# A recurrent pair loop: two steps per turn of TensorE's inner loop, one projection per group, and the split of the state on GpSimd

**Profile.** The page is one execution under the profiler, slowest core; times in us unless marked ns, Lnnn a source line. Parts: engine busy times, 40 slices in busy tenths (PEclk is TensorE's granted clock), DMA queues, the critical chain, the costliest instruction groups (busy, mean ns, idle before and its releaser), DMA issues.

```text
span 8971.7 us, 1050872 instructions
## 1 busy us (share of the span) xinstructions
PE 8283.6 (92%) x472080; PEld 7582.6 (85%) x472080; DVE 5908.8 (66%) x34722; ACT 4568.0 (51%) x26367; POOL 1071.9 (12%) x4362
## 2 busy tenths in 40 slices
PE   6999999999999999999999999999999999999998
PEld 5888888888888888888888888888888888888887
DVE  4666666666666666666666666666666666666665
ACT  3555555555555555555555555555555555555554
POOL 1111111111111111111111111111111111111110
PEclk8999999999999999999999999999999999999999
DMA  1000000000000000000000000000000000000000
GB/s 64 10 11 11 10 10 11 12 10 10 11 12 10 10 11 12 10 10 11 12 10 10 11 12 10 10 10 12 10 10 10 13 10 10 10 13 10 10 10 8
DMA packets 133303, 104.84 MB, mean 12 GB/s; under 512 B 14976, under 2 KB 132096, under 8 KB 132096
## 3 DMA queue, kind: packets, MB, share of 16 engines
q1 hardware_dynamic: 133248, 104.20, 3.8%
HBM read 62.20 MB, written 41.94 MB: 12 GB/s over the span
## 4 chain that ended last, share of the span: by engine, by line
PE 92%; issue 7%; DVE 1%; ACT 0%; DMA 0%; SPq 0%; DVEq 0%; ACTq 0%; POOL 0%
PE ps_c L453 27%; PE ps_r L453 23%; PE ps_z L430 20%; PE ps_l L441 16%; PE ps_mid L419 6%; PE ps_proj L419 2%; DVE ps_c L628 0%; PE ps_proj L502 0%; DVE l_T L624 0%; DMA rnn_h<-w_rnn_h 0%; ACT scan_add L866 0%; ACT rnn_hist L828 0%; DVE l_pre L677 0%; DVE l_parts L695 0%; DVE rnn_h L662 0%
## 5 line engine op out<-in xcount | busy, mean ns | idle before, releaser
L453 PE MATMUL ps_c<-c_h,rh 128*2 128x64 f32 x131072 | 2209.7, 219 | 0.3 <-issue 0.3
L453 PEld LDWEIGHTS ps_c<-c_h,rh 128*2 128x2 f32 x131072 | 2037.8, 85 | 14.3 <-issue 0.5
L849 ACT ACTIVATE r_tanh<-ps_r 128x4 f32<-128x4 f32 x4096 | 711.7, 174 | 2500.0 <-DVE ps_r L628 2423.2
L628 DVE STREAM_TRANSPOSE ps_r<-ps_r 128x64 f32<-128x64 f32 x4096 | 1087.2, 265 | 1341.9 <-PE ps_r L453 1217.4
L441 PE MATMUL ps_l<-rnn_h_parts,l_parts 128*6 128x128 bf16 x98304 | 1763.8, 220 | 48.8 <-DVE l_parts L695 42.6
L628 DVE STREAM_TRANSPOSE ps_c<-ps_c 128x64 f32<-128x64 f32 x5118 | 1352.4, 264 | 680.3 <-PE ps_c L453 651.5
L453 PEld LDWEIGHTS ps_r<-r_h,h_odd 128*2 128x2 f32 x65536 | 918.0, 85 | 830.6 <-issue 469.6
L453 PE MATMUL ps_r<-r_h,h_odd 128*2 128x64 f32 x65536 | 1103.5, 219 | 547.4 <-issue 539.2
L441 PEld LDWEIGHTS ps_l<-rnn_h_parts,l_parts 128*6 128x6 bf16 x98304 | 1488.3, 86 | 57.3 <-ACT ps_l L788 48.5
L453 PE MATMUL ps_r<-r_h,h_even 128*2 128x64 f32 x65536 | 1109.3, 219 | 14.7 <-DVE h_even L776 8.8
L430 PE MATMUL ps_z<-z_h,h_odd 128*2 128x128 f32 x32768 | 1088.5, 273 | 0.0
(11 more groups left out here) (87 smaller groups left out, 9165.5 us busy)
## 6 DMA issues: line engine op xcount, KB each, us to landing
gates_spill<-gates_rows SPq DMA_DIRECT2D x128, 192.0 KB, 1.9
gates_seeds<-gates_spill SPq DMA_DIRECT2D x512, 48.0 KB
x_next<-xT SPq DMA_DIRECT2D x128, 64.0 KB, 1.7
x_mid<-xT SPq DMA_DIRECT2D x128, 64.0 KB, 1.7
rnn_spill<-rnn_rows SPq DMA_DIRECT2D x128, 64.0 KB, 1.5
rnn_seeds<-rnn_spill SPq DMA_DIRECT2D x512, 16.0 KB
y_out<-y SPq DMA_DIRECT2D x128, 64.0 KB, 1.6
rcz_x<-w_rc_x SPq DMA_DIRECT2D x1, 2048.0 KB, 9.2
```

The lines of the kernel that those rows point to most:

```text
L453: last = nc.tensor.matmul(pair[QUAD * j:QUAD * j + B, n, at:at + W], stationary(k), w[:, k, P * j + W * n:P * j + W * (n + 1)], start=Fals ...
L628: nc.vector.transpose(pieces[n].rearrange("p k r -> p (k r)"), pair[:, n, at:at + W]).then_inc(T_done[n], inc)
L849: nc.scalar.activation(r_tanh[:, k, :], r_T[n][:, :, 0:B], ACT.Tanh, scale=-0.5).then_inc(r_tanh_done[n], 1)
```

**Old kernel.**

| what | value |
|---|---|
| time, median of three runs | 8982.6 us |
| profiled execution, its own time | 8973.57 us |
| its span in the profile | 8971.7 us |
| mean granted TensorE clock | 0.995 of full speed |
| TensorE matmul busy | 8283.6 us (92%), 472,080 instructions |
| VectorE busy | 5908.8 us (66%), 34,722 instructions |
| ScalarE busy | 4568.0 us (51%), 26,367 instructions |
| GpSimd busy | 1071.9 us (12%), 4,362 instructions |
| chain that ended last | PE 92%, issue 7%, DVE 1% |

**Computes.**

```python
# RNN:          h = tanh(h @ Wh + x_t @ Wx + b)                    x = x + h
# attention:    w = softmax over the 2 sequences of <cond, x_s> / sqrt(512)   x = x + x * w
# dense:        x = x + tanh(x @ W_ih.T + cond @ W_hh.T + biases)
# GRU, with a propagation after every fourth step:
def step(h, inp):
    z = sigmoid([x_t, h] @ Wz + bz)
    r = sigmoid([x_t, h] @ Wr + br)
    h_cand = tanh([x_t, r * h] @ Wh + bh)
    h_new = (1 - z) * h + z * h_cand
    h_next = tanh(h_new @ Wp + bp) if prop else h_new
    return h_next, h_new                                            # x = x + h_new
```

**Change tried.** TensorE: the inner loop runs over the step count itself, two turns per group, and holds only two steps; the propagation and one choice among four pieces (softmax logits, mid, all gates, RNN input) follow it. Before, the softmax logits stood after the first pair of the chunk, mid after the first group, and the gates were cut into two halves after the second and third. GpSimd: it takes over the split of the RNN's state from VectorE, and its program is written step by step, with the chunk's work placed at steps. VectorE's and ScalarE's pieces of that work move to later steps (the logits from step 2 to 4, the reciprocal from 3 to 5, mid's transpose from 5 to 8, its tanh from 6 to 9, the exponent from 2 to 4).

```diff
@@ GpSimd @@
+            def split(i, u):
+                t = STEPS * i + u
+                pool.wait_ge(l_high_done, t + 1)
+                pool.wait_ge(l_tanh_done, t + 1)
+                for tile in (l_rest[:, :, :], l_parts[:, :, 1, :]):
+                    last = tt(tile, rnn_hist[:, :, B * (u % STEPS):B * (u % STEPS + 1)], l_parts[:, :, 0, :], ALU.subtract)
+                last.then_inc(l_rest_done, 1)
+                pool.wait_ge(l_rest_done, t + 1)
+                if rnn_runs(i, u + 1):
+                    pool.wait_ge(l_seeded, t + 2)
+                tt(l_parts[:, :, 2, :], l_rest[:, :, :], l_parts[:, :, 1, :], ALU.subtract).then_inc(l_ready, 1)
...
+                for u in range(STEPS):
+                    if gru and u > 0:
+                        output(i, u - 1)
+                    if mid and u == 5:
+                        pool.wait_ge(expd_done, i)
+                        tt(denom[:, :], by_step(expd[:, :])[:, :, 0], by_step(expd[:, :])[:, :, 1], ALU.add).then_inc(denom_done, 1)
+                    if rnn_behind(i, u):
+                        split(i, u - 1)
+                    if mid and u == 0:
...
@@ TensorE @@
-            def project_gates(i, tiles):
-                if tiles[0] == 0:
-                    pe.wait_ge(x3_new_done, i)
-                last = product(ps_mid, ROWS, lambda k: x3_new[:, k, :], lambda k, j: rcz_x[:, k, j, :], 3 * P, tiles)
-                if tiles[-1] == KT - 1:
-                    last.then_inc(gates_in_product, 1)
+            def project_gates(i):
+                pe.wait_ge(x3_new_done, i)
+                product(ps_mid, ROWS, lambda k: x3_new[:, k, :], lambda k, j: rcz_x[:, k, j, :], 3 * P).then_inc(gates_in_product, 1)
...
             with nc.Fori(LAG, CHUNKS, engines=[pe.engine], head_slot={pe.engine: 0}) as i:
                 with nc.Fori(0, GROUPS, engines=[pe.engine]) as q:
-                    with nc.Fori(0, PROP // 2, engines=[pe.engine]) as v:
-                        t = STEPS * i + PROP * q + 2 * v
+
+                    behind = STEPS * i + (PROP * q + 2 - STEPS * LAG)
+                    with nc.Fori(behind, behind + PROP, 2, engines=[pe.engine]) as t:
                         for u in range(2):
-                            step(True, True, t + u, t + u - STEPS * LAG, u)
-                        with pe.If(v < 1):
-                            with pe.If(q < 1):
-                                softmax_logits(i)
+                            step(True, True, t + (u - 2 + STEPS * LAG), t + (u - 2), u)
+                    propagation(behind + (PROP - 3))
+                    with pe.If(q < 2):
+                        with pe.If(q < 1):
+                            softmax_logits(i)
+                        with pe.Else():
+                            project_mid(i)
+                    with pe.Else():
+                        with pe.If(q < 3):
+                            project_gates(i)
+                        with pe.Else():
+                            with pe.If(i < CHUNKS - 2):
+                                project_rnn_input(i + 2)
                             with pe.Else():
                                 pe.nop()
-                        with pe.Else():
-                            propagation(STEPS * i + PROP * q + PROP - 1 - STEPS * LAG)
-                            with pe.If(q < 2):
-                                with pe.If(q < 1):
-                                    projections(i, 0)
-                                with pe.Else():
-                                    projections(i, 1)
...
@@ VectorE @@
                         if rnn_behind(i, u):
                             rnn_T(i, u - 1)
                             if not gru:
                                 rnn_pre(i, u - 1)
-                                rnn_rest(i, u - 1)
-                                rnn_low(i, u - 1)
...
-                        if rnn_behind(i, u):
-                            rnn_rest(i, u - 1)
 
                         dve.wait_ge(z_product, t + 1)
                         transposed(flat(z_T[:, :, :]), ps_z).then_inc(z_T_done, 1)
-                        if rnn_behind(i, u):
-                            rnn_low(i, u - 1)
...
```

More of the change, by code:

```diff
@@ L350, in iteration, with by_step @@
+            def by_step(tile):
+                return tile.rearrange("p (t b) -> p t b", b=B)
             def iteration(i):
                 rnn, mid, gru, proj = running(i)
[L352 to L367, removed]
@@ L369, in iteration @@
                 if gru:
                     after(pool, stored, 16 * (i - LAG))
[L372 to L403, removed]
+                for u in range(STEPS):
[7 more added lines that the diff above has]
+                    if mid and u == 0:
+                        pool.wait_ge(x_mid_loaded, 16 * i)
+                        tt(x1[:, :, :], x_mid[:, :, :], rnn_hist[:, :, :], ALU.add).then_inc(x1_done, 1)
+                    if mid and u == 1:
+                        pool.wait_ge(x1_done, i)
+                        for k in range(KT):
+                            last = tt(by_step(qx[:, k, :]), by_step(x1[:, k, :]), cond[:, k, :].unsqueeze(1).to_broadcast([P, STEPS, B]), ALU.mult)
+                        last.then_inc(qx_done, 1)
+                    if mid and u == 2:
+                        pool.wait_ge(qx_done, i)
+                        tt(qx_half[:, :, :], qx[:, 0:2, :], qx[:, 2:4, :], ALU.add).then_inc(qx_half_done, 1)
+                        pool.wait_ge(qx_half_done, i)
+                        tt(qx_sum[:, :], qx_half[:, 0, :], qx_half[:, 1, :], ALU.add).then_inc(qx_sum_done, 1)
+                    if mid and u == 4:
+                        pool.wait_ge(top_done, i)
+                        tt(by_step(shifted[:, :]), by_step(logit[:, :]), top[:, :].unsqueeze(2).to_broadcast([P, STEPS, B]),
+                           ALU.subtract).then_inc(shifted_done, 1)
+                    if mid and u == 5:
+                        pool.wait_ge(inv_done, i)
+                        tt(by_step(weight[:, :]), by_step(expd[:, :]), inv[:, :].unsqueeze(2).to_broadcast([P, STEPS, B]),
+                           ALU.mult).then_inc(weight_done, 1)
+                        pool.wait_ge(weight_done, i)
+                        tt(weight1[:, :], weight[:, :], ones[:, :], ALU.add).then_inc(weight1_done, 1)
+                        pool.wait_ge(weight1_done, i)
+                        tt(x2[:, :, :], x1[:, :, :], weight1[:, :].unsqueeze(1).to_broadcast([P, KT, ROWS]), ALU.mult).then_inc(x2_done, 1)
+                    if mid and u == 8:
+                        pool.wait_ge(mid_T_done, i)
+                        for k in range(KT):
+                            last = tt(by_step(mid_pre[:, k, :]), by_step(mid_T[:, k, :]),
+                                      h_term[:, k, :].unsqueeze(1).to_broadcast([P, STEPS, B]), ALU.add)
+                        last.then_inc(mid_pre_done, 1)
+                    if mid and u == 9:
+                        pool.wait_ge(mid_tanh_done, i)
+                        tt(x3_new[:, :, :], x2[:, :, :], mid_tanh[:, :, :], ALU.add).then_inc(x3_new_done, 1)
@@ L404, in iteration @@
                 if gru:
+                    output(i, STEPS - 1)
                     pool.wait_ge(y_ready, STEPS * (i - LAG + 1))
@@ L534, in propagation @@
                                early=((0, 0), (1, 0)))
[L536 to L540, removed]
             for i in range(LAG):
@@ L546, in _ @@
                     step(True, False, STEPS * i + u, None, u)
-                    if i > 0 and u == 1:
+                    if i > 0 and u == 3:
                         softmax_logits(i)
[L549 to L553, removed]
+                    if i > 0 and u == 7:
+                        project_mid(i)
+                    if i > 0 and u == 11:
+                        project_gates(i)
+                    if u == 15:
+                        project_rnn_input(i + 2)
             pe.wait_ge(r_seeded, 1)
@@ L587, in _ @@
             with nc.Fori(CHUNKS, CHUNKS + LAG, engines=[pe.engine], head_slot={pe.engine: 0}) as i:
                 with nc.Fori(0, GROUPS, engines=[pe.engine]) as q:
-                    with nc.Fori(0, PROP // 2, engines=[pe.engine]) as v:
-                        t = STEPS * i + PROP * q + 2 * v
+                    behind = STEPS * i + (PROP * q + 2 - STEPS * LAG)
+                    with nc.Fori(behind, behind + PROP, 2, engines=[pe.engine]) as t:
                         for u in range(2):
[L592 to L597, removed]
-                        with pe.Else():
[L599 to L610, removed]
-                                with pe.Else():
-                                    pe.nop()
@@ new lines, in _ @@
+                            step(False, True, None, t + (u - 2), u)
+                    with pe.If(STEPS * i + PROP * q < STEPS * (CHUNKS + LAG) - PROP):
+                        propagation(behind + (PROP - 3))
+                    with pe.Else():
+                        pe.nop()
```

(34 more changed lines are left out.)

**Forecast.** TensorE was taken to bound the kernel, its idle time being its own instruction stream. 181 us saved, 101 us given back and 20 us returned made 100 us net: 8883 us, range 8785 to 8990 us.

**After the run.** New time over old: 0.9605, so faster.

| | before | after |
|---|---|---|
| median time | 8986.0 us (8972.6 to 8993.0, 4 runs) | 8630.3 us (8622.0 to 8636.3, 4 runs) |
| ratio | 1 | 0.9605, 95% interval 0.9589 to 0.9622 |
| span of the profiled execution | 8971.7 us | 8634.5 us |
| matmul busy on TensorE | 8283.6 us (92%) | 8298.3 us (96%) |
| VectorE / GpSimd busy | 5908.8 / 1071.9 us | 5485.2 / 2221.8 us |

The kernel is 3.95% faster, 356 us, where 100 us had been forecast. TensorE's busy time hardly moved; the time came out of its idle time.

A forecast was written before the change was run, and what follows sets the result against it.

The forecast's parts named there:

- What bounds the kernel: Whole kernel: TensorE, busy 92% of the span, bounds it; nearly all the rest is waiting for its own instruction stream, 541.2 us.
- What stays of the gap: TensorE's steady loop, between pairs of steps: 0.45 of 0.81 us idle stays, so 504 x 0.36 = 181 us saved.
- The step number: TensorE's inner loop: most address arithmetic ahead of the first wait goes, counted with the choices in the 181 us saved.
- What is given back: TensorE's group ends, one projection per group: 0.8 us more idle per chunk, 101 us lost; loop exits may return 20 us.
- The split on GpSimd: RNN state split moved from VectorE: done 0.79 us after ScalarE's tanh, which just fits before ps_l's weight load.
- The feared loss of 0.1 us on every step: Rival: GpSimd's split 0.1 us late in each of 2,016 steps, costing 200 us, 9085 us; chance of slower 0.16.
- the first term: Saving at the boundary between pairs in TensorE's inner loop: 504 x 0.36 = 181 us.
- the second: Loss at TensorE's group ends from one projection per group: 101 us, with perhaps 20 us returned at the loop's exit.

**Why the prediction was right in kind and wrong in size.**

The main cause of the 356 us is that the choices were taken out of TensorE's inner loop. Before the change, from the start of the RNN's product to the start of the next GRU product took 1.66 us between the two pairs of a group, and 0.70 us inside a pair; after it, 0.88 us. With the two choices put back inside the changed loop the same boundary took 1.65 us and the kernel 9077.1 us, against 8630.3 us without them. The trace's records of control instructions show it directly: the branches of the choices took 0.62 us at a boundary before the change and are gone, and a shorter calculation of the step number gave another 0.17 us.

**What bounds the kernel.** The prediction said that the rest of TensorE's time is nearly all waiting for nothing but its own instruction stream, and that VectorE and ScalarE have slack. That held: the wait of the r product for the stream went from 541.2 to 75.8 us, TensorE's busy time stayed within 15 us, and the span fell by 337 us.

**What stays of the gap: the step that failed.** The prediction put the idle time left at the jump back at 0.45 of 0.81 us, a share that no row gave, and so 181 us of saving. No marked idle time stayed; the boundary became 0.74 to 0.79 us shorter in three groups of a chunk and 0.62 us in the one that had the softmax logits in it, 2.93 us per chunk, 369 us over 126 chunks. The estimate left more than half of the gap to what the change keeps, the jump back and the rest of the arithmetic. By the trace the jump back took 0.21 us before and after, no more than one taken branch of a choice, and all control instructions that stay take 0.41 us; the first 0.16 us of it passes while weight loads of the product before are still being issued, so that the boundary is only 0.18 us longer than the plain distance. One choice with empty branches put into the changed loop cost 0.46 us at the boundary and 0.34 us at the loop's exit, 359 us in all, which cancels the whole gain (8988.8 us). A second choice, nested in the first, made it 9103.0 us. Nothing had to be jumped over for that, so the instructions' own time is the price: with and without choices, in five kernels, the distance over the boundary is the time of its control instructions and 0.52 us.

By the Trainium skill, page "Advanced Engine Details and Errata", section "Control Flow Timing", a branch takes about 51 ns and a compare-and-branch about 108 ns. An estimate from that page for the two compares and the one jump that the first turn no longer passes is 0.27 us; the trace does not agree, with 68, 208 and 169 ns for the three, and 0.62 us with the pauses behind them.

**The step number.** The prediction counted it with the choices. With the number worked out at the head of the body again, and the choices left outside, the kernel took 8737.6 us: 107 us more than the changed kernel, and 0.14 us more at a boundary. That the choices alone bring back 1.65 of 1.66 us looks as if nothing were left for the arithmetic. But by the trace the choice that was put back has an operation of its own for its condition, 0.10 us, which covers most of what the arithmetic still saves; with both choices put back empty the boundary was 1.61 us. Before the change the choices took 0.62 us and the longer arithmetic 0.17 us: together 0.79 us, against 0.77 us by which the distance between the products fell.

**What is given back.** The prediction took 101 us for the group that has only the softmax logits, less 20 us at the loops' exits (a figure that no row gave; they became about 0.03 us shorter, some 15 us), 81 us net. The traces give 0.23 us per chunk, 29 us. The idle time behind the softmax logits is 0.65 us, near the 0.8 us forecast; but the gap behind mid went from 0.43 to 0 or 0.15 us, and that behind the RNN's input from 0.80 to about 0.5 us, as the groups' path has fewer control instructions as well: in the trace five instead of eight behind mid, nine instead of twelve behind the RNN's input. The profile names ScalarE's tanh of the propagation as what ended the wait behind the softmax logits. The forecast had named the jump back alone. The rows show both: the tanh ended at 4598.97 us, the last control instruction at 4599.06 us, and the next product began at 4599.11 us. By these rows the tanh would have held most of that idle time without any jump back. With the choices back inside the loop it was the stream that came last: the idle time was 0.87 us, and the tanh had ended 0.34 us before the product. No run took one of the two away by itself.

**The split on GpSimd.** Forecast at 0.79 us after ScalarE's tanh, it took 0.80 us, and the weight load that needs it still came 0.09 us later. The feared loss of 0.1 us on every step did not come. It is no gain either: with the split back on VectorE alone the kernel took 8619.0 us. VectorE's 424 us of relief lay off the path.

**The sum.** 181 - 81 = 100 us forecast, 369 - 29 = 340 us by the traces, where the profiled spans differ by 337 us and the medians by 356 us. The direction was right; the first term was half its size and the second nearly three times too large, both in the main for the same reason, the price of control instructions, and the time fell 155 us below the range.

**What to carry to other kernels.**

Where an engine's stream is full and the profile writes "issue" in front of the first product of a loop's body, count the control instructions that lie there on each turn (in these traces a branch took 0.07 to 0.21 us), and take choices out of the inner loop before anything else; a choice with empty branches is not free. Let the loop's register be the number that the first wait needs. Then look at the size of the body before unrolling the loop away: a loop whose body is not fetched again on every turn can be far better than none.

**What the runs showed of the hardware that was not expected.**

- A choice on TensorE's stream right behind the short bf16 products (48 in 0.70 us) cost 0.27 to 0.46 us each time it was passed. Behind the gates' 2.79 us of wide products the group's whole path of choices and jump back showed no idle time in the changed kernel. The records of control instructions show why: between the pairs the first of them starts 0.16 us before the last weight load of the short product, in six kernels with an inner loop, and so has little to hide behind; behind the gates the last one ended 0.70 us before the next product's first weight load (4565.34 and 4566.04 us).
- A branch of TensorE's stream took 65 to 83 ns in most records where the instruction behind it came next, and 202 to 217 ns where it jumped; the jump at the end of a choice's first half took 169 ns.
- Writing out four steps in place of a loop of two took the time from 8630.3 to 15987.9 us. The instruction queue went from 23 to 4,553 packets, 9.0 more for each of the 504 groups of the steady loop, and 74.60 MB / 4,553 is 16.4 KB a packet: the body was fetched again on every turn. The jump back at a group's end took 4.84 us in the record ahead of the gap of 5.31 us, where it takes 0.21 us in the changed kernel. By the rows a step is 416 weight loads and matmuls (128 + 64 + 128 + 96), the propagation 128 and the four projections 208, so the group's loop has about 2,000 instructions written out, and about 1,170 with the loop of two, the control instructions not counted. The Trainium skill, page "Runtime: NRT & Kernel Launch", section "Instruction fetch mechanics", gives TensorE 2,048 instructions of memory, refilled in 16 KiB blocks; the packet size agrees, and the refetching fits a body that just fails to lie in it with its loop's control and alignment. Where between 1,170 and 2,000 the limit lies, no run here shows. The mean granted clock of that kernel was 0.894 against 0.994; in the 5.5 us behind its gap of 5.31 us it was 0.60, and the product there took 1.89 us where it takes 1.07 us in the changed kernel.
